# Rotary query embedding in a decoder layer: multiplied out of PSUM, sine product swapped by DMA, added by GpSimd

## What was changed

The rotary product stays in PSUM and VectorE multiplies it there twice, by a cosine table into the rotary half of a new tile `qq` and by a sine table (sign rearranged) into `q_sin`. This stands early in its step, behind the statistics of the input and ahead of both normalisations and the mask. The DMAs swap the halves of `q_sin` into `q_sw`, and GpSimd adds `q_sw` in one instruction of 128x1024, between the softmax subtraction and the softmax normalisation. The latent rows of a group go to `qq` in one ScalarE copy. A pair's scores become two accumulated matmuls of 64 rows each, latent and rotary.

```diff
-        q_rope = sb("q_rope", [P, HP, P])
+        q_sin = sb("q_sin", [P, HP, P])
-        qall = sb("qall", [P, 2, H, P])
+        qq = sb("qq", [P, 2, 2, HP, P])
 ...
             def swap_halves(t):
-                eng.wait_ge(b_q_out, 4 * t + 2)
+                eng.wait_ge(b_q_parts, 2 * t + 2)
+                need(eng, b_q_rot, t)
                 for to, half in halves:
-                    eng.dma_start(q_sw[to, :, :], q_rope[half, :, :]).then_inc(q_swapped, 16)
+                    eng.dma_start(q_sw[to, :, :], q_sin[half, :, :]).then_inc(q_swapped, 16)
 ...  GpSimd
+            def add_rope(t, p):
+                eng.wait_ge(q_swapped, 64 * (t + 1))
+                eng.tensor_tensor(qq[:, p, 1, :, :], qq[:, p, 1, :, :], q_sw[:, :, :], ALU.add).then_inc(b_q_rot, 1)
                     submax(eng, i, p, N, b_max, b_exp, b_diff)
                 if live(i + 1):
-                    eng.wait_ge(b_rstd, upto(i + 3))
 ...
-                    eng.wait_ge(b_q_parts, 2 * (i + 1) + 1)
-                    add_rope(eng, 1 - p, 1, b_q_second)
-                    eng.wait_ge(b_q_second, 2 * (i + 1) + 2)
+                    add_rope(i + 1, 1 - p)
 ...  ScalarE
-            def queries_rope_out(t, p, g):
 ...
-                for s in range(2):
-                    last = eng.activation(q_heads[p][rows[s], s, 4 * g:4 * g + 4, :],
-                                          bank[g][rows[s], :].rearrange("p (h t) -> p h t", h=4), ACT.Copy)
+                eng.activation(qq[:, p, 0, 4 * g:4 * g + 4, :].rearrange("p h t -> p (h t)"), bank[g][:, :], ACT.Copy).then_inc(b_q_lat, 1)
 ...  TensorE
-                for s in range(2):
-                    for b in range(BPT):
-                        last = eng.matmul(quad[64 * b:64 * b + 64, s, :].rearrange("p (h q) -> p h q", h=HP),
-                                          kall[:, p, s, 64 * b:64 * b + 64], q_heads[p][:, s, :, 64 * b:64 * b + 64],
-                                          start=True, stop=True)
+                for part in range(2):
+                    for s in range(2):
+                        for b in range(BPT):
+                            last = eng.matmul(quad[64 * b:64 * b + 64, s, :].rearrange("p (h q) -> p h q", h=HP),
+                                              kall[rows[s], p, s ^ part, 64 * b:64 * b + 64],
+                                              qq[rows[s], p, part, :, 64 * b:64 * b + 64], start=part == 0, stop=part == 1)
 ...  VectorE
-            def rope_queries(t, g):
-                for part, table in ((q_rope[:, 4 * g:4 * g + 4, :], cos_t), (q_sw[:, 4 * g:4 * g + 4, :], sin_t)):
-                    part = part.rearrange("p h (b q) -> p (h b) q", b=BPT)
-                    last = eng.tensor_tensor(part, part, table[:, None, :].to_broadcast([P, HP, N]), ALU.mult)
+            def rope_queries(t, p, g):
+                eng.wait_ge(b_q_ps, 4 * t + g + 1)
+                need(eng, b_st_ps, t - 1)
+                need(eng, q_swapped, 64 * t)
+                src = bank[g][:, :].rearrange("p (h q) -> p h q", q=N)
+                for dst, table in ((qq[:, p, 1, 4 * g:4 * g + 4, :], cos_t), (q_sin[:, 4 * g:4 * g + 4, :], sin_q)):
+                    last = eng.tensor_tensor(dst.rearrange("p h (b q) -> p (h b) q", b=BPT), src,
+                                             table[:, None, :].to_broadcast([P, HP, N]), ALU.mult)
 ...
                     statistics(i + 2, p, xall[:, i + 2, :], x1_in[p], nth(i + 2, p), stat, mv, b_stat, b_mean, b_xh)
+                if live(i + 1):
+                    rope_queries(i + 1, 1 - p, 0)
+                    rope_queries(i + 1, 1 - p, 1)
 ...
                     quantise(i - 2, p)
-                if live(i + 1):
-                    eng.wait_ge(q_swapped, 64 * (i + 2))
-                    rope_queries(i + 1, 1)
-                    rope_queries(i + 1, 0)
-                    eng.wait_ge(b_q_parts, 2 * (i + 1) + 2)
-                    add_rope(eng, 1 - p, 0, b_q_first)
```

More of the change, by code:

```diff
@@ L84, in decoder_layer @@
                   w_uk_t, w_kr, w_uv_t, w_o, w_ff, b_ff, ident_c, causal_c, parity_c,
-                  cos_c, sin_c, kidx_c, x1_dram, out):
+                  cos_c, sin_c, sin_q_c, kidx_c, x1_dram, out):
     with ExitStack() as ctx:
@@ L106, in decoder_layer @@
         sin_t = sb("sin_t", [P, N])
+        sin_q = sb("sin_q", [P, N])
         kidx = sb("kidx", [P, N])
@@ L123, in decoder_layer @@
         wkr = sb("wkr", [KVC, R])
-        qall = sb("qall", [P, 2, H, P])
-        wo = qall[:, :, :, :].rearrange("p a h t -> p (a h t)").rearrange("p (h e) -> p h e", h=H)
+        qq = sb("qq", [P, 2, 2, HP, P])
+        wo = qq[:, :, :, :, :].rearrange("p a c h t -> p (a c h t)").rearrange("p (h e) -> p h e", h=H)
         wq_latent = sb("wq_latent", [QC, HP, 2 * KVC])
@@ L223, in decoder_layer @@
             "b_k_ps", "b_k_out", "b_k_parts", "b_k", "b_k_turned", "b_kvn_ps", "b_kvn"))
-        b_q_ps, b_q_out, b_q_parts, b_q_first, b_q_second = (sem(s) for s in (
-            "b_q_ps", "b_q_out", "b_q_parts", "b_q_first", "b_q_second"))
+        b_q_ps, b_q_lat, b_q_parts, b_q_rot = (sem(s) for s in ("b_q_ps", "b_q_lat", "b_q_parts", "b_q_rot"))
         q_swapped = sem("q_swapped")
@@ L265, in decoder_layer @@
         rows = (slice(0, 64), slice(64, P))
-        q_heads = [qall[:, p, :, :].rearrange("c (h s) t -> c s h t", s=2) for p in range(2)]
-        def add_rope(eng, p, g, done):
-            for s in range(2):
-                own = rows[1 - s]
-                eng.tensor_tensor(q_heads[p][own, s, 4 * g:4 * g + 4, :], q_rope[own, 4 * g:4 * g + 4, :],
-                                  q_sw[own, 4 * g:4 * g + 4, :], ALU.add).then_inc(done, 1)
         def submax(eng, t, p, width, maxed, exped, done):
@@ L321, in load_cross_weights @@
                 eng.dma_start(sin_t[:, :], sin_c).then_inc(in_cross_w, 16)
+                eng.dma_start(sin_q[:, :], sin_q_c).then_inc(in_cross_w, 16)
                 eng.dma_start(wk[:, :, 0:KVC], w_kvc.rearrange("(k p) c -> p k c", p=P)).then_inc(in_cross_w, 16)
@@ L324, in load_cross_weights @@
                 for s in range(2):
-                    eng.dma_start(wq_rope[:, :, R * (1 - s):R * (2 - s)], w_qr_pairs[s]).then_inc(in_cross_w, 16)
+                    eng.dma_start(wq_rope[:, :, R * s:R * (s + 1)], w_qr_pairs[s]).then_inc(in_cross_w, 16)
                 for dst, src in ((wkvc_t, w_kvc_t), (wkr, w_kr)):
@@ L580, in contexts @@
                                quad[:, 2:4, :].rearrange("p b (h q) -> p b h q", h=HP), ACT.Copy).then_inc(b_c, 1)
-            def queries_rope_out(t, p, g):
[L583 to L588, removed]
             def queries_latent_out(t, p, g):
                 eng.wait_ge(b_q_ps, 4 * t + g + 3)
-                for s in range(2):
-                    last = eng.activation(q_heads[p][rows[s], s, 4 * g:4 * g + 4, :],
-                                          bank[g][rows[s], :].rearrange("p (h t) -> p h t", h=4), ACT.Copy)
-                last.then_inc(b_q_out, 1)
+                need(eng, b_st_ps, t - 1)
+                eng.activation(qq[:, p, 0, 4 * g:4 * g + 4, :].rearrange("p h t -> p (h t)"), bank[g][:, :], ACT.Copy).then_inc(b_q_lat, 1)
             def squares(t, p):
@@ L614, in step_b @@
                     scores_t(i, p)
-                if live(i + 1):
-                    queries_rope_out(i + 1, 1 - p, 0)
-                    queries_rope_out(i + 1, 1 - p, 1)
                 if live(i - 2) and not last:
@@ L740, in product @@
                 elif kind == "keys":
-                    eng.wait_ge(in_cross_w, 16 * 12)
+                    eng.wait_ge(in_cross_w, 16 * 13)
                     for k in range(KT):
@@ L808, in queries @@
                 for g in groups:
-                    need(eng, b_q_out, 4 * t + 2 * kind + g - 1)
+                    if kind == 0:
+                        need(eng, b_q_lat, 2 * t + g - 1)
+                    else:
+                        eng.wait_ge(b_q_parts, 2 * t + g + 1)
                     for h in range(4):
@@ L816, in scores_b @@
             def scores_b(t, p):
-                eng.wait_ge(b_q_out, 4 * t + 4)
-                eng.wait_ge(b_q_first, 2 * t + 2)
-                eng.wait_ge(b_q_second, 2 * t + 2)
+                eng.wait_ge(b_q_lat, 2 * t + 2)
+                eng.wait_ge(b_q_rot, t + 1)
                 eng.wait_ge(b_k_turned, t + 1)
@@ L857, in weigh_b @@
                     for b in range(BPT):
-                        rows = slice(64 * b, 64 * b + 64)
                         last = eng.matmul(quad[64 * s:64 * s + 64, 2 + b, :].rearrange("p (h q) -> p h q", h=HP),
-                                          kvn[rows, p, :], pv[rows, :, s, :], start=True, stop=True)
+                                          kvn[rows[b], p, :], pv[rows[b], :, s, :], start=True, stop=True)
                 last.then_inc(b_c_ps, 1)
@@ L1150, in shape_constants @@
         "sin_c": np.concatenate([-sin, sin, -sin, sin]).astype(np.float32),
```

(1 more changed line is left out.)

## The program it belongs to

```python
kv_c = kv @ W_kvc                      # 64 latent columns
q_c  = q @ W_dq                        # 96 columns
q_nope = q_c @ W_uq ; q_rope = _rope(q_c @ W_qr)      # 16 heads, 64 rotary columns each
k_nope = kv_c @ W_uk; k_rope = _rope(kv_c @ W_kr)     # one rotary key for all heads
# _rope: concat([x1*cos - x2*sin, x1*sin + x2*cos]) over the two halves of 32
scores = (q_nope . k_nope + q_rope . k_rope) / sqrt(192)
attn = softmax(where(k_id in [seg-8, seg], scores, -1e30))
x = x + (attn . v) @ W_o
```

## The kernel as it stood

| | |
|---|---|
| time, median of 3 runs | 466.19 us (464.93 to 466.68) |
| span of the profiled execution | 459.9 us |
| PE busy | 351.8 us (77%) |
| DVE busy | 347.2 us (76%); 190.6 of the 210 us from 230 to 440 us |
| ACT, POOL busy | 220.2 us (48%), 211.6 us (46%) |
| one step of the second sweep | 18.20 us (scores begin at 318.55 and at 336.75 us) |
| cosine product of 128x512 on DVE (L1059) | 0.68 us median; they begin 0.60 us apart when back to back |
| four matmuls of 64 rows to 64 columns, 512 wide (L859) | 1.09 us |
| copy of a rotary group out of PSUM (L588) | begins 3.14 us after the scores, 0.60 us |

### One profiled run, no edit

The page is one execution under the profiler, slowest core; times in us unless marked ns, Lnnn a source line. Parts: engine busy times, 40 slices in busy tenths (PEclk is TensorE's granted clock), DMA queues, the critical chain, the costliest instruction groups (busy, mean ns, idle before and its releaser), DMA issues. The chain is left out here.

```text
span 459.9 us, 11408 instructions
## 1 busy us (share of the span) xinstructions
PE 351.8 (77%) x4108; PEld 271.0 (59%) x4108; DVE 347.2 (76%) x655; ACT 220.2 (48%) x494; POOL 211.6 (46%) x246
## 2 busy tenths in 40 slices
PE   1888888988787558887788797877877887988571
PEld 0766666766575355675576576655755765666350
DVE  1366676676553666888988988989889889889864
ACT  1324344334326253584583664754845836646421
POOL 1143334334331342566466564654654656656322
PEclk9989999999979777999999989999999999998996
DMA  6840111111012310121131220320311302202000
GB/s 163 286 164 26 38 33 47 39 31 33 26 36 65 73 48 22 47 71 46 36 80 24 59 70 11 83 57 23 80 45 35 80 16 63 57 0 59 11 11 23
DMA packets 19069, 25.48 MB, mean 55 GB/s; under 512 B 5152, under 2 KB 16224, under 8 KB 18912
## 3 DMA queue, kind: packets, MB, share of 16 engines
q1 hardware_dynamic: 18608, 24.24, 19.1%
q10 hardware_dynamic: 432, 0.85, 0.7%
HBM read 12.50 MB, written 4.19 MB: 36 GB/s over the span
## 5 line engine op out<-in xcount | busy, mean ns | idle before, releaser
L289 POOL TENSOR_TENSOR pn<-pe,ri 128x512 f32<-128x512 f32 (+1 forms) x31 | 45.3, 1460 | 79.8 <-DVE ri L993 61.9
L281 POOL TENSOR_TENSOR sd<-sm,mx 128x512 f32<-128x512 f32 (+1 forms) x31 | 45.6, 1472 | 65.6 <-DVE mx L985 65.6
L274 POOL TENSOR_TENSOR qall<-q_rope,q_sw 64x512 f32<-64x512 f32 x32 | 51.2, 1599 | 43.9 <-DVE q_sw L1059 42.7
L827 PE MATMUL quad<-qall,kall 128*64 128x512 f32 x128 | 35.5, 676 | 35.6 <-DVE qall L274 35.6
L868 PE MATMUL bank<-wvo,ctxo 128*128 128x256 f32 x256 | 59.7, 386 | 2.9 <-ACT ctxo L579 2.9
L563 ACT ACTIVATE st<-quad 128x1024 f32<-128x1024 f32 x16 | 16.4, 1023 | 90.6 <-PE quad L827 90.6
L868 PEld LDWEIGHTS bank<-wvo,ctxo 128*128 128x128 f32 x256 | 47.8, 192 | 10.8 <-ACT ctxo L579 4.7
L477 ACT ACTIVATE pe<-sd 128x512 f32<-128x512 f32 (+1 forms) x32 | 27.0, 843 | 32.0 <-POOL sd L281 31.5
L1059 DVE TENSOR_TENSOR q_sw<-q_sw,sin_t 128x512 f32<-128x512 f32 x32 | 40.8, 1274 | 0.0
L662 PE MATMUL bank<-xt,wqkv 128*128 128x128 f32 x256 | 39.4, 300 | 0.5 <-ACT xt L465 0.5
L812 PEld LDWEIGHTS bank<-qct,wq_rope 96*128 96x128 f32 x256 | 31.2, 198 | 14.1 <-issue 13.0
(11 more groups left out here) (110 smaller groups left out, 717.4 us busy)
## 6 DMA issues: line engine op xcount, KB each, us to landing
q_sw<-q_rope SPq DMA_DIRECT2D x64, 128.0 KB, 2.3
xall<-x SPq DMA_DIRECT2D x16, 128.0 KB
qall<-w_o SPq DMA_DIRECT2D x1, 2048.0 KB, 11.9
x_dram<-x SPq DMA_DIRECT2D x16, 128.0 KB
xall<-x_dram SPq DMA_DIRECT2D x16, 128.0 KB, 2.1
ctxt<-ctx_t SPq DMA_DIRECT2D x16, 128.0 KB, 2.0
out<-res SPq DMA_DIRECT2D x16, 128.0 KB, 1.7
wqkv<-w_qkv_t ACTq DMA_DIRECT2D x2, 384.0 KB, 6.7
```

Source lines behind the costliest of these rows:

```text
L274: eng.tensor_tensor(q_heads[p][own, s, 4 * g:4 * g + 4, :], q_rope[own, 4 * g:4 * g + 4, :], q_sw[own, 4 * g:4 * g + 4, :], ALU.add).then_ ...
L281: eng.tensor_tensor(sd[:, p, 0:m].rearrange("p (h k) -> p h k", h=H), sm[:, p, 0:m].rearrange("p (h k) -> p h k", h=H), mx[:, p, :, None]. ...
L289: eng.tensor_tensor(pn[:, p, 0:m].rearrange("p (h k) -> p h k", h=H), pe[:, p, 0:m].rearrange("p (h k) -> p h k", h=H), ri[:, p, :, None]. ...
L827: last = eng.matmul(quad[64 * b:64 * b + 64, s, :].rearrange("p (h q) -> p h q", h=HP), kall[:, p, s, 64 * b:64 * b + 64], q_heads[p][:, s ...
```

## On the chip

The edit cost 2.4% of the run time.

The changed kernel takes 476.51 us (median of 4 runs, 473.74 to 480.06); the kernel before takes 466.44 us (464.93 to 467.55). The ratio of the runs is 1.0237 (that of the two medians 1.022), with a 95% interval of 1.0174 to 1.03: slower, clear of the noise, by about two per cent, and whether by more than two is not settled. The profiled executions span 471.6 us after and 459.9 us before.

A forecast was written before the change was run, and what follows sets the result against it. VectorE limited the 18.2 us step; afterwards the circle from scores to scores (17.0 us), lengthened by GpSimd's addition to 18.6 or 18.9 us, would bound it. Fifteen steps at +0.4 to +0.7 us add 6 to 10: 472 us, range 446 to 481.

The forecast's parts named there:

- The two engines: GpSimd and VectorE in the second sweep: GpSimd's 128x1024 addition was expected to fall on VectorE's quantisation.
- The sign: Direction of the whole kernel's time: slower, chance 0.52; faster was given 0.35 and within half a per cent 0.13.
- the hold-up: Second sweep: GpSimd's addition delays VectorE's quantisation, then turn and projection; step 18.9 or 18.6 us, from 18.2.
- The addition holds up the next quantisation instruction: Second sweep: GpSimd's addition, directly behind its subtraction, delays VectorE's next quantisation instruction, by about 1.9 us.
- The circle of the step: Second sweep: scores, rotary queries, products, normalisations, mask, maximum, quantisation, turn, projection, back to scores; 17.0 us.
- The accumulated scores: TensorE's scores, split into two sets in the second sweep's step: an estimated 0.2 us more.
- the mask: VectorE in the second sweep: the early products move the mask and all behind it 0.55 us later.
- The step of the sum that failed: TensorE's projection within the second sweep's circle, counted at 3.69 us.
- Fifteen equal steps: Second sweep: fifteen steps, each +0.4 to +0.7 us, make +6 to +10 us.
- The way to the other side: Second sweep: quantisation slips past the addition, step 17.0 us, saving 18 to 20 us, ending at 447 us; faster: 0.35.

## Afterwards

### Why the prediction was right, and where its sum was not

The main cause of the slowdown: GpSimd's addition of 128x1024 starts directly behind its softmax subtraction and falls on VectorE's quantisation. The scaling `hr` takes 2.33 us instead of 0.35, TensorE waits 2.6 to 2.7 us for the quantised tile instead of 0.8, and in most steps the clock then falls to half, so that the projection takes 5.38 us instead of 3.69. With the addition put off until after the quantisation, and nothing else altered, the kernel took 436.8 us, against 464.8 before and 476.5 with the change.

- **Forecast of 472 us, slower, with a range of 446 to 481 us.** Measured: 476.5 us. The two engines and the instruction that is held up were right. The sign and the nearness of the number were in part luck: the forecast put +6 to +10 us down to the hold-up alone, and with the hold-up kept and the clock restored the kernel came out 1.2% faster than before. It became slower through a loss of clock that the sum did not hold.
- **The addition holds up the next quantisation instruction by about 1.9 us.** Right. The addition takes 2.40 us rather than 1.9, but `hr` starts 0.2 us behind it, and the delay is 2.33 - 0.35 = 1.98 us. The lesson was in the profile before: one quantisation instruction took 1.58 us beside the GpSimd subtraction and its like 0.35 us alone. The Trainium skill, "SBUF — State Buffer", section "Who interferes with whom", gives the rule behind it: a `tensor_scalar` in a two-port mode and a GpSimd instruction exclude each other for the whole instruction. This case's trace agrees: 2.33 us beside the addition, 0.35 us once the addition waits; that `hr` ran in such a mode no run shows.
- **The circle of the step (from scores to the next scores) without the hold-up is 17.0 us.** Too long: 16.42 us was measured with the addition put off. The accumulated scores cost nothing (1.95 us against 1.94; 0.2 us had been put down), the mask came 0.3 to 0.4 us later and not 0.55, and the remaining 0.2 us came of counting to the end of the feed-forward, ahead of which the scores can start, in a step that ran slightly long. So the hold-up alone makes steps of 18.4 us, and not the 18.6 to 18.9 us of the forecast.
- **The step of the sum that failed: the projection was taken at 3.69 us in every step.** In nine of the twelve steady steps it took 5.38 us, at a granted clock of 0.50 in its middle, which makes 15.2 of the 19.1 us by which these twelve steps grew. The forecast had the wait ahead of it, and did not ask what a wait does to the clock. The profile before had a case: one step's scores, behind a wait of 2.02 us, took 2.93 us where those of the other steps took 1.94, and the granted clock fell to 0.50 within it. With matmuls that do no useful work put into the wait, the hold-up stayed, every steady projection took 3.69 us, and the kernel took 460.4 us, ratio 0.9877 (0.9805 to 0.9948) to the kernel before. The predicted mechanism alone thus ends slightly faster than before; it is the clock that makes the change slower. The Trainium skill, "TensorE: Matmul & The Clock Gate", section "What's actually happening", says that the clock has two levels and follows how busy the engine has been; the trace agrees, with 0.50 and 1.00 granted.
- **Fifteen equal steps.** Wrong at the start. In the first two steps there is nothing to quantise, and the change saves 8.0 us there (26.64 us against 34.65), although the addition holds up a key sum (2.32 and 2.34 us) and TensorE waits for the addition once (3.33 us). Some 1.8 us of the 8.0 is clock: the two sets of scores took 1.95 and 3.58 us where they had taken 3.68 each. The sum counted these steps as losses.
- **The way to the other side, 447 us if the quantisation slips past the addition.** That is the kernel with the addition put off: 436.8 us. The mechanism is as named; as far as the profiles show, the size differs mainly by the shorter circle and by the two first steps.

The delay also needs a road to the end. With the projection put ahead of the turn (the transposition of the quantised tile) on TensorE, `hr` still took 2.34 us, but TensorE's next work no longer waited for it, and the kernel took 430.3 us.

### What to carry to other kernels

When work moves to another place on GpSimd, look at which VectorE instructions will run beside it, and whether TensorE's next instruction in order waits for them: here a delay of 2 us a step, in a chain of small instructions, and the lower clock that followed outweighed 23 us less busy time on VectorE in all. Where the sum leaves TensorE a new wait of some microseconds, price the matmuls behind it at the lower clock as well, as nine of twelve ran here. One wait that puts the off-path instruction behind the critical ones, or another order on TensorE, was worth 40 to 46 us here (476.5 us against 436.8 and 430.3).

### What the runs showed of the hardware

- A wait of 2.63 us ahead of the projection was followed by half clock and one of 2.71 us was not, in the same execution, so the idle time just ahead does not decide it alone, and what does stays open (the two pairs of lines, from the changed kernel). In the kernel before, waits of 1.6 to 2.0 us ahead of the scores were followed by the lower clock in one of thirteen steps, tiles 2 to 14 (last line, 2.93 us in place of 1.94, granted clock 0.50 from 265.2 to 268.4 us):

```profile
295.65 0.27 PE L858 MATMUL bank<-ident_b,xq 128*128 128x128 bf16 x2 [2.71 <-DVE xq L1073]
295.78 3.69 PE L848 MATMUL bank<-wvo,ctxo 128*128 128x256 f32 x16
...
314.05 0.27 PE L858 MATMUL bank<-ident_b,xq 128*128 128x128 bf16 x2 [2.63 <-DVE xq L1073]
314.17 5.38 PE L848 MATMUL bank<-wvo,ctxo 128*128 128x256 f32 x16
...
264.20 2.93 PE L827 MATMUL quad<-qall,kall 128*64 128x512 f32 x8 [2.02 <-DVE qall L274]
```

- Two accumulated sets of four 64-row, 64-column matmuls, 512 wide, took 1.95 us, as long as one set of four with 128 rows and 64 columns (1.94 us).
- On GpSimd a 128x1024 addition of two full operands took 2.40 us, a subtraction with 16 broadcast columns 1.90 us.
